# K and Q weights of heads 1 to 12 copied as bf16 into DRAM ahead of attention, and the last residual buffer of down's first phase moved by 8 KB

### What is the reference?

```python
x = x + attn(layernorm(x), wq, wk, wv, wo)          # 16 heads, causal softmax
h = layernorm(x)
x = x + (silu(h @ w_gate.T) * (h @ w_up.T)) @ w_down.T
```

### What was edited?

The program for GpSimd's queue issues 24 copies from DRAM to DRAM, with a cast from f32 to bf16: twelve after the last of V's weights, twelve after the first Q weights. Heads 1 to 12 then load their K and Q weights from the bf16 copies, each waiting for the semaphore of its group of three heads. The tile r2 moves from 32768 to 40960 bytes behind H1; its load waits for the product "m2" of the job instead of "m4", and stands on SyncE's queue ahead of a reload of t1 and the store of unit 6. The output-projection weights 6 to 11 are issued before the wait for all transposes of the last head instead of behind it.

```diff
-    "r2":     (H1 + 32768, [128, 2, QR], F32),
+    "r2":     (H1 + 40960, [128, 2, QR], F32),
...
+    k.wqc = nc.dram_tensor("wqc", [COPIED, 128, NKT, 128], BF16)
+    k.wkc = nc.dram_tensor("wkc", [COPIED, 128, NKT, 128], BF16)
...
     last = down_job(7, "first")
+    sp.wait_ge(k.p_m, n_m(last, "m2"))
+    r_load(7)
     sp.wait_ge(k.p_m, n_m(last, "m1"))
     sums_back(0, 0)
     r_store(6)
-    sp.wait_ge(k.p_m, n_m(last, "m4"))
-    r_load(7)
...
+    def weight_copies(first, last):
+        for i in range(first, last):
+            pool.dma_start(out=k.wkc[i, :, :, :], in_=k.wk[i + 1, :, :, :]).then_inc(k.d_copy[i // GROUP], 16)
+            pool.dma_start(out=k.wqc[i, :, :, :], in_=k.wq[i + 1, :, :, :]).then_inc(k.d_copy[i // GROUP], 16)
+
+    def w_load(h, name, f32, copy, done):
+        if 1 <= h <= COPIED:
+            pool.wait_ge(k.d_copy[(h - 1) // GROUP], 32 * GROUP)
+            pool.dma_start(out=sb[name][:, :, :], in_=copy[h - 1, :, :, :]).then_inc(done, 16)
+        else:
+            pool.dma_start(out=sb[name][:, :, :], in_=f32[h, :, :, :]).then_inc(done, 16)
+
+    weight_copies(0, 6)
     pool.wait_ge(k.p_vs, 50)
     pool.dma_start(out=sb["wqf"][:, :, :], in_=k.wq[0, :, :, :]).then_inc(k.d_wqf, 16)
+    weight_copies(6, COPIED)
     chunk_done(n_q(0, 1))
-    pool.dma_start(out=sb["wq"][:, :, :], in_=k.wq[1, :, :, :]).then_inc(k.d_wq, 16)
+    w_load(1, "wq", k.wq, k.wqc, k.d_wq)
...
-    for of in range(4, 6):
+    for of in range(4, 12):
         wob_load(of)
     for i in range(NQ):
         pool.wait_ge(k.d_pt[i], 16 * NH)
-    for of in range(6, 8):
-        wob_load(of)
     xr_load(7)
-    for of in range(8, 16):
+    for of in range(12, 16):
         wob_load(of)
```

More of the change, by code:

```diff
@@ L39 @@
 PT_TOT = 9984
+COPIED = 12
+GROUP = 3
 SB0 = 16512
@@ L360, in build_nc @@
         k.d_wqf = sem("d_wqf")
+        k.d_copy = sems("d_copy", COPIED // GROUP)
         k.d_pt = sems("d_pt", NQ)
@@ L1507, in pool_program @@
         chunk_done(n_k(h, 3))
-        pool.dma_start(out=sb["wk"][:, :, :], in_=k.wk[h + 1, :, :, :]).then_inc(k.d_wk, 16)
+        w_load(h + 1, "wk", k.wk, k.wkc, k.d_wk)
         if h > 0:
@@ L1514, in pool_program @@
             chunk_done(n_q(h + 1, 1))
-            pool.dma_start(out=sb["wq"][:, :, :], in_=k.wq[h + 2, :, :, :]).then_inc(k.d_wq, 16)
+            w_load(h + 2, "wq", k.wq, k.wqc, k.d_wq)
         if h == 10:
```

### Where does the old version spend its time?

One profiled execution on the slowest core, in us unless ns is written; L12 is line 12 of the kernel. 1 busy time (PEld: TensorE's weight loads), 2 busy tenths in 40 slices (PEclk: granted clock), 3 DMA queues, 4 the chain that ended last, 5 costly groups with the idle time before them and its releaser, 6 DMA issues.

```text
span 2019.9 us, 27537 instructions; the slowest of 8 cores (2001.8 to 2019.9 us)
## 1 busy us (share of the span) xinstructions
PE 1967.4 (97%) x9696; PEld 934.3 (46%) x9696; DVE 1242.3 (62%) x1620; ACT 438.3 (22%) x721; POOL 253.2 (13%) x478
## 2 busy tenths in 40 slices
PE   5999999999998999999999999999899999999999
PEld 3544445555554554444444444444344444444444
DVE  5636657777776755765656656655445555547564
ACT  3600024444443420111111111100111211110100
POOL 0100000000000011111111111111111111211110
PEclk9999999999999999999999999999899999999999
DMA  9920049899999979688888556888666655659873
GB/s 251 216 47 1 11 74 124 130 134 130 124 147 113 136 147 183 116 128 131 134 134 154 84 88 130 173 180 171 155 91 88 90 87 84 86 87 212 172 153 84
DMA packets 320341, 251.47 MB, mean 124 GB/s; under 512 B 244432, under 2 KB 248656, under 8 KB 317264
## 3 DMA queue, kind: packets, MB, share of 16 engines
q0 software_dynamic: 71840, 144.73, 46.4%
q1 hardware_dynamic: 248368, 104.99, 25.8%
HBM read 313.62 MB, written 28.31 MB: 169 GB/s over the span
## 4 chain that ended last, share of the span: by engine, by line
PE 91%; DMA 5%; DVE 1%; SPq 1%; issue 1%; POOL 0%; ACT 0%; DVEq 0%; POOLq 0%; ACTq 0%
PE psA L744 32%; PE psB L744 16%; PE psW L599 10%; PE psW L744 8%; PE psW L589 5%; PE psA L512 5%; PE psA L533 3%; PE psW L633 3%; PE psA L618 2%; DMA pt<-p 2%; PE psB L533 1%; PE psW L709 1%; PE psA L709 1%; SPq L1372 1%; DMA wva<-wva_t 1%; DMA r<-x2t 1%
## 5 line engine op out<-in xcount | busy, mean ns | idle before, releaser
L1155 DVE TENSOR_TENSOR psB<-m,psA 128x1024 f32<-128x1024 f32 x94 | 115.5, 1229 | 306.5 <-PE psA L744 306.5
L744 PE MATMUL psA<-h,s 128*128 128x512 bf16 x992 | 226.8, 382 | 9.3 <-DVE r L1176 9.3
L599 PE MATMUL psW<-h,wk 128*128 128x512 bf16 x1024 | 230.2, 379 | 0.0
L744 PE MATMUL psB<-t,a 128*128 128x512 bf16 x816 | 186.4, 379 | 0.0
L744 PE MATMUL psA<-h,a 128*128 128x512 bf16 x752 | 170.0, 379 | 0.0
L744 PEld LDWEIGHTS psA<-h,s 128*128 128x128 bf16 x992 | 97.6, 98 | 128.6 <-issue 13.3
L1289 ACT ACTIVATE p<-psA,stats 128x1280 bf16<-128x1280 f32 (+1 forms) x64 | 105.4, 1647 | 230.9 <-DVE stats L970 230.9
L599 PEld LDWEIGHTS psW<-h,wk 128*128 128x128 bf16 x1024 | 100.2, 98 | 117.7 <-issue 0.2
L1145 DVE TENSOR_TENSOR psW<-m,psA 128x512 f32<-128x512 f32 x94 | 65.4, 696 | 140.8 <-PE psA L744 138.7
L1345 ACT COPY m<-psW 128x512 f32<-128x512 f32 x94 | 55.1, 587 | 417.6 <-DVE r L1184 164.8
L744 PE MATMUL psW<-t,s 128*128 128x512 bf16 x560 | 133.6, 379 | 1.1 <-DVE psW L1145 1.1
(11 more groups left out here) (190 smaller groups left out, 2602.5 us busy)
## 6 DMA issues: line engine op xcount, KB each, us to landing
a<-wg_t POOLq DMA_DIRECT2D x124, 256.0 KB, 6.6
a<-wd_t POOLq DMA_DIRECT2D x96, 256.0 KB, 7.6
a<-wu_t POOLq DMA_DIRECT2D x64, 256.0 KB, 6.6
r<-x2t SPq DMA_DIRECT2D x16, 1024.0 KB, 10.4
xt<-xkv SPq DMA_DIRECT2D x14, 1024.0 KB, 6.5
wk<-wk_t POOLq DMA_DIRECT2D x16, 512.0 KB, 7.3
xr<-xkv POOLq DMA_DIRECT2D x16, 512.0 KB, 6.3
x2t<-piece SPq DMA_DIRECT2D x128, 64.0 KB, 5.9
```

Of the source, the lines that this page charges most:

```text
L599: mm = pe.matmul(bank(k, b), sb["wk"][:, cc, :], h1[:, cc, c * 512:(c + 1) * 512], start=(cc == 0), stop=(cc == NKT - 1))
L744: mm = pe.matmul(bank(k, b), left[:, c, :], right(c), start=(c == 0 and not more), stop=(c == 7), skip_group_check=more)
L1155: dve.tensor_tensor(k.psB[:, :], twice, cross, AOP.add).then_inc(k.v_post, 1)
```

### How fast was the old version?

| | us |
|---|---|
| time, median of 3 runs | 2024.59 (2023.37 to 2026.02) |
| span of the profiled execution, slowest core (core 3) | 2019.9 |
| spans of all 8 cores | 2001.8 to 2019.9 |
| TensorE matmul busy | 1967.4 (97%) |
| VectorE / ScalarE / GpSimd busy | 1242.3 / 438.3 / 253.2 |
| DMA queue of GpSimd / of SyncE, share of 16 engines | 46.4% / 25.8% |

### What did the forecast say?

TensorE, busy 97% of the span, was taken as the bound, so only its waits count: 12 + 7.5 + 2 us won, 12.5 lost, net about 9 us faster, hence 2016 us, range 2000 to 2033.

### What happened to the run time?

Run time went up by 0.73%.

| | before | after |
|---|---|---|
| time, median of 6 runs, us | 2023.98 | 2038.53 |
| span of the profiled execution, slowest core, us | 2019.9 (core 3) | 2038.1 (core 4) |
| spans of all 8 cores, us | 2001.8 to 2019.9 | 2021.4 to 2038.1 |

The changed kernel is slower: ratio to before 1.0073, 95% interval 1.0057 to 1.0089, which is 0.0073 x 2024 = 14.8 us.

What follows compares the result with a forecast made beforehand.

Steps and rivals of the forecast that it cites:

- the size of that wait: TensorE before head 1's Q projection: new wait of about 11 us, plus about 1.5 us of lower clock.
- The queue's order: GpSimd's queue: head 1's Q weights queue behind the second twelve copies, landing near 287 us, wanted at 276.12.
- The residual buffer: Turn from down's phase one to two: load about 9 us earlier removes most of 9.3 us wait; about 12 with clock.
- The relief in attention: Attention: half-size loads for heads 1 to 12 win most of 7.5 us in three waits for transposed probabilities.
- The wait of 2.1 us for output-projection weights: Output projection: issuing eight output weights in one go should win the 2.1 us.
- The prediction's own way to the other side: Copies at 110 GB/s last 57 us, head 1's Q wait some 30 us, time about 2033 us; slower had chance 0.31.
- won terms: Slowest core: 12 us at the phase turn, 7.5 in attention, 2 for output-projection weights, all counted as won.
- these three waits: Slowest core: 9.3 us for residual additions, 7.5 for transposed probabilities, 2.1 for output-projection weights, mostly to be won.

### Why was the prediction wrong?

The forecast was 2016 us, faster by about 9, in a range of 2000 to 2033; the time is 2038.53 us, ratio 1.0073 (1.0057 to 1.0089).

**The main cause.** The second twelve weight copies are issued at 243.7 us on the one queue that also carries head 1's Q weights, and take about 59 us; the Q weights, issued at 262.40, land at 308.3, and TensorE stands still for 31.9 us on the slowest core (28.0 to 32.7 on the eight), during which its granted clock falls to 0.50 of full speed. Moving only these twelve copies ahead, behind V's last weights, removed the wait and took the kernel to 2001.75 us, 37 us below the change and ratio 0.9865 to before. Letting head 1's Q weights pass in front of the copies moved the wait to the K weights behind them (29.3 to 33.1 us) and left the time at 2038.59 us, ratio 1.0053.

**The step that failed: the size of that wait.** The prediction saw this wait and gave it 11 us, because it costed the twelve copies at 165 GB/s of written bytes, hence 38 us. That rate was of loads into SBUF, which only read DRAM. The copies wrote 105 to 108 GB/s while the Q weights waited, hence the 59 us. Counting all bytes that touch DRAM, the two agree, by an estimate from these rates: an f32 load into bf16 reads 2 x 165 = 330 GB/s; a copy with a cast writes about 110 and reads 220, again 330. When the twelve copies read bf16 instead of f32 they wrote 152 to 174 GB/s on one core, about 165 read and 165 written, and the wait fell to 9.9 to 14.7 us. Three kinds of transfer fit one sum of about 330 GB/s per core; whether the limit lies in the DRAM or in the DMA engines, whose share was near 1.0 in all three, these runs do not tell. The Trainium skill's page "HBM Reference", section "Specifications (TRN2)", puts a core's share of its memory at about 358 GB/s when both cores of a pair stream; the 330 estimated here, reads and writes taken together, lie 8% below it.

**The queue's order: right.** The prediction let head 1's Q weights queue behind the copies instead of passing them, and the trace shows 45.9 us from issue to landing of that load against a median of 11.1 before. The Trainium skill's "DMA: Bandwidth & Descriptors", section "Two DMAs through the same engine are not ordered", says that descriptors of one queue on one engine start in order, though they may finish otherwise; the 45.9 us of this trace fit that order, while the starts themselves no run here shows.

**The residual buffer: right.** About 12 us were forecast for loading the last residual tile five products earlier, 9.3 of them a wait and the rest lowered clock. With that part alone the kernel took 2016.83 us, ratio 0.9953 (0.9911 to 0.9995), about 9.5 us; the waits of 5.1 to 9.6 us for the residual additions at the turn were gone on all cores.

**The relief in attention: right.** Of 7.5 us of waits for transposed probabilities on core 3 most were counted as won, as loads of half the bytes leave the DMA engines to the transposes. In the changed kernel they are gone there and at most 0.5 us on any core, with the DMA share of core 3 from 345 to 640 us down from 0.98 to 0.75. With all 24 copies issued behind V's last weights the largest total on any core is 2.0 us; with the residual part alone, and so without copies, it was still 9.9. The wait of 2.1 us for output-projection weights is gone on core 3 too, with at most 0.6 us on any core; the new order of those loads was not tried by itself.

**The sum with the right term.** Won 12 + 7.5 + 2 = 21.5 us; lost 31.9 us and 5.37 - 3.62 = 1.8 us of lower clock: 12 us slower, where 14.8 were measured. The prediction's own way to the other side had this case, 110 GB/s and a wait of 30 us, but at 2033 us, still too low, as the range was. Its won terms were those of the slowest core of before (core 3, 18.9 us in these three waits), where the eight cores had 11.6 us in them on average, while the new wait falls on all. Averaged over the cores of the two profiled executions, the new wait costs 30.8 us and the three old ones fall by 10.9, together 19.9 us, where the mean span rose by 17.8, from 2010.1 to 2027.9 us. Core 4 had only 5.7 + 1.0 us of such waits to win, and became the slowest. It rose from 2001.8 to 2038.1 us: besides the 33.7 us of the new wait and its lowered clock, its waits for VectorE's additions in the feed-forward jobs grew by 5.7 us (2.2 to 7.9), and 16 matmuls behind one of them took 6.39 us where 3.62 is usual. Why those additions came later on this core was not traced; in the six executions of the changed kernel the slowest core was core 4 twice, core 0 twice, and cores 6 and 7 once each.

### What carries over to other kernels?

Transfers put into an idle stretch of the DMA engines must be through before the next load that shares their queue is wanted: count their end from issue time and pace, and put them at the start of the idle stretch, not at its end. Cost a copy from DRAM to DRAM by the bytes it reads plus the bytes it writes, about 330 GB/s per core here; the rate of a load into SBUF, 165 GB/s written, is no price for it. And where a change wins waits that differ from core to core but adds one that falls on all, take the sum on every core and not only on the slowest of before: here the three old waits ranged from 6.7 to 18.9 us, and the new one from 28.0 to 32.7.

### What was not expected of the hardware?

A DRAM to DRAM copy with a cast from f32 to bf16 wrote 105 to 121 GB/s per core with all eight cores at it, a copy of bf16 152 to 174 on the core shown, a load from f32 into bf16 in SBUF 165 to 169, all with the DMA engines' share near 1.0. That fits one limit on bytes read plus written in DRAM, though a limit inside the DMA engines is not ruled out; whether a core running alone would go faster was not tried.
